# Attention's output projection from split fp32r operands in place of f32 ones

## What was changed

`cx` becomes one [128, 224] buffer. After VectorE has written a quad's `cx`, ScalarE rounds it to fp32r (`cx_hi`) and GpSimd subtracts (`cx_lo = cx - cx_hi`). The weights are loaded into `wo_raw` and split in the first batch, in its steps 12 to 15, by ScalarE (`wo_hi`) and VectorE (`wo_lo`). Each f32 product becomes three fp32r products: hi by hi, hi by lo, lo by hi. The projection waits for `cxlo_done` in place of `cx_done`. In the diff `low_cx` is GpSimd's, `high_cx` and `high_wo` are ScalarE's, `low_wo` and the lines around `cx_done` VectorE's, `out_products` TensorE's. Some buffers share memory to make room (`x2o` and `xn2` in `wo_raw`, `aff8` in `sm`).

```diff
-        wo_sb = sb(st, "wo_sb", [P, DC, D])
+        wo_hi, wo_lo = sb(st, "wo_hi", [P, DC, D], F32R), sb(st, "wo_lo", [P, DC, D], F32R)
+        sb(st, "wo_line", [P, LINE + LINE // 2])
+        cx_hi, cx_lo = sb(st, "cx_hi", [P, NG, QC, P], F32R), sb(st, "cx_lo", [P, NG, QC, P], F32R)
...
-        c_r, cx = sb(st, "c_r", [P, S]), sb(st, "cx", [P, NG, S])
+        c_r, cx = sb(st, "c_r", [P, S]), sb(st, "cx", [P, S])
...
-        x2o, xn2 = sb(st, "x2o", [QP, QC, D]), sb(st, "xn2", [QP, QC, D])
+        wo_raw = sb(st, "wo_raw", [P, 2 * QC, D])
+        x2o, xn2 = wo_raw[0:QP, 0:QC], wo_raw[0:QP, QC:2 * QC]
...
-                            sp.dma_start(wo_sb[:], wo).then_inc(att_in, 16)
+                            sp.dma_start(wo_raw[:], wo).then_inc(att_in, 16)
...
+                def low_cx(b, q):
+
+                    hold(cxhi_done, NG * b + q + 1)
+                    nc.gpsimd.tensor_tensor(cx_lo[:, q, :, 0:QP], cx[:].rearrange("p (c n) -> p c n", c=QC), cx_hi[:, q, :, 0:QP],
+                                            ALU.subtract).then_inc(cxlo_done, 1)
...
                         if not last:
                             if t in (2, 4):
                                 sines(b + 1, t // 2 - 1)
+                        if t % HG == 0:
+                            if t >= 2 * HG:
+                                low_cx(b, t // HG - 2)
+                            elif not first:
+                                low_cx(b - 1, t // HG + 2)
...
                 def end():
+                    low_cx(B - 1, NG - 2)
+                    low_cx(B - 1, NG - 1)
                     root(B - 1, 1, 2 * B)
...
+                def high_cx(b, q):
+
+                    act.wait_ge(cx_done, NG * b + q + 1)
+                    if q == 0:
+                        after(act, rest_made, R_USES * (b - 1) + R_Y + QC)
+                    nc.scalar.activation(cx_hi[:, q, :, 0:QP], cx[:].rearrange("p (c n) -> p c n", c=QC), ACT.Copy).then_inc(cxhi_done, 1)
+
+                def high_wo(k):
+                    act.wait_ge(att_in, 32)
+                    nc.scalar.activation(wo_hi[:, k], wo_raw[:, k], ACT.Copy).then_inc(wohi_done, 1)
...
                         if t % HG == 0:
+                            if t >= 2 * HG:
+                                high_cx(b, t // HG - 2)
+                            elif not first:
+                                high_cx(b - 1, t // HG + 2)
                             if t >= HG:
                                 copy_parts(b, t // HG - 1)
                             elif not first:
                                 copy_parts(b - 1, NG - 1)
+                        if first and t >= H - DC:
+                            high_wo(t - (H - DC))
...
                 def end():
+                    high_cx(B - 1, NG - 2)
                     copy_parts(B - 1, NG - 1)
                     for u in range(LEAD):
                         ...
+                    high_cx(B - 1, NG - 1)
...
                     dve.wait_ge(r_copied, NG * b + q + 1)
-                    if q == 0:
-                        after(dve, rest_made, R_USES * (b - 1) + R_Y + QC)
-                    nc.vector.tensor_tensor(cx[:, q], o_ps[:, 0:S], c_r[:], ALU.mult).then_inc(cx_done, 1)
+                    after(dve, cxlo_done, NG * b + q)
+                    nc.vector.tensor_tensor(cx[:], o_ps[:, 0:S], c_r[:], ALU.mult).then_inc(cx_done, 1)
+
+                def low_wo(k):
+                    dve.wait_ge(wohi_done, k + 1)
+                    nc.vector.tensor_tensor(wo_lo[:, k], wo_raw[:, k], wo_hi[:, k], ALU.subtract).then_inc(wolo_done, 1)
...
+                        if first and t >= H - DC:
+                            low_wo(t - (H - DC))
...
+                def out_products(o, q, qc):
+
+                    nc.tensor.matmul(o, cx_hi[:, q, qc, 0:QP], wo_hi[:, q, :], start=(q == 0), stop=False)
+                    nc.tensor.matmul(o, cx_hi[:, q, qc, 0:QP], wo_lo[:, q, :], start=False, stop=False)
+                    return nc.tensor.matmul(o, cx_lo[:, q, qc, 0:QP], wo_hi[:, q, :], start=False, stop=(q == NG - 1))
...
                         if qc == 0:
-                            pe.wait_ge(att_in, 32)
+                            pe.wait_ge(wolo_done, DC)
                             pe.wait_ge(ahead_free, F_USES * (B if last else b + 3))
-                            pe.wait_ge(cx_done, NG * (b + 1))
+                            pe.wait_ge(cxlo_done, NG * (b + 1))
...
-                        mm = nc.tensor.matmul(w_ps[0:QP, :], cx[:, q, qc * QP:qc * QP + QP], wo_sb[:, q, :],
-                                              start=(q == 0), stop=(q == NG - 1))
+                        mm = out_products(w_ps[0:QP, :], q, qc)
...
-                        pe.wait_ge(att_in, 32)
-                    pe.wait_ge(cx_done, NG * b + quads[-1] + 1)
+                        pe.wait_ge(wolo_done, DC)
+                    pe.wait_ge(cxlo_done, NG * b + quads[-1] + 1)
...
-                        mm = nc.tensor.matmul(m_ps[qc][0:QP, 0, :], cx[:, q, qc * QP:qc * QP + QP], wo_sb[:, q, :],
-                                              start=(q == 0), stop=(q == NG - 1))
+                        mm = out_products(m_ps[qc][0:QP, 0, :], q, qc)
...
```

More of the change, by code:

```diff
@@ L655, in attend @@
         lmax, lsum = sb(st, "lmax", [QP, QC]), sb(st, "lsum", [QP, QC])
-        aff8 = [sb(st, f"aff8_{j}", [BE, S]) for j in range(2)]
+        aff8 = [sm[0:BE, j, 0, 0:S] for j in range(2)]
         top_v, top_i = sb(st, "top_v", [BE, TOPK]), sb(st, "top_i", [BE, TOPK], U32)
@@ L679, in attend @@
         pv_done, cx_done = sem("pv_done"), sem("cx_done")
+        cxhi_done, cxlo_done, wohi_done, wolo_done = sem("cxhi_done"), sem("cxlo_done"), sem("wohi_done"), sem("wolo_done")
         lsub_done, lexp_done, aff_done = sem("lsub_done"), sem("lexp_done"), sem("aff_done")
@@ L850, in body @@
                                 sines(b + 1, t // 2 - 1)
+                        if t % HG == 0:
[3 more added lines that the diff above has]
+                                low_cx(b - 1, t // HG + 2)
+                        if not last:
                             if t == 6:
@@ L1298, in logits @@
                 def logits(b):
+                    pe.wait_ge(att_in, 32)
                     pe.wait_ge(rest_free, R_USES * b + R_LOGIT + 1)
```

## What the kernel has to compute

```python
def _L0_xattn_ref(query, key, value, mask, W_q, W_k, W_v, W_o):
    ...
    attn = jax.nn.softmax(scores, axis=-1)
    ctx = jnp.einsum('bhqk,bhkd->bhqd', attn, V)
    ctx = ctx.transpose(0, 2, 1, 3).reshape(b, -1, D_MODEL)
    return jnp.einsum('bsd,ed->bse', ctx, W_o)
...
x = x + jnp.tanh(g_xattn[0]) * _L0_xattn_ref(_layernorm(x, axis=-1), ctx_1024, ctx_1024, mask_Bx1xSxS2_ik0, L0_xattn_W_q, L0_xattn_W_k, L0_xattn_W_v, L0_xattn_W_o)
x = x + jnp.tanh(g_ffn[0]) * _L0_ffn_ref(_layernorm(x, axis=-1), L0_ffn_gate_w, L0_ffn_w_gate, L0_ffn_w_up, L0_ffn_w_down)
```

## Baseline

| what | value |
|---|---|
| median of 3 runs | 1772.78 us (1771.05 to 1773.83) |
| the profiled execution's own time | 1771.65 us |
| its span in the profile | 1769.9 us |
| granted TensorE clock, mean | 0.981 of full |
| TensorE busy | 1702.7 us (96%) |
| VectorE busy | 1037.8 us (59%) |
| ScalarE busy | 834.9 us (47%) |
| GpSimd busy | 234.2 us (13%) |
| busy from 426 to 485 us (59 us, about one batch) | TensorE 58.81, VectorE 52.59, ScalarE 48.77, GpSimd 17.19 us |
| `project_out`, f32, 128x512 (L1262) | 112 TensorE records, mean 592 ns |
| `project_last`, the same (L1275) | 16 TensorE records |

### Profiler output for the unedited kernel

How to read it: one execution, slowest core, us unless ns; L and a number is a source line. 1 busy time by engine, 2 the same in 40 slices (tenths; PEclk the granted TensorE clock), 3 DMA queues, 4 the chain that set the end, 5 groups by cost and what they waited for, 6 DMA issues and landing times.

```text
span 1769.9 us, 28536 instructions
## 1 busy us (share of the span) xinstructions
PE 1702.7 (96%) x10502; PEld 1515.3 (86%) x10502; DVE 1037.8 (59%) x1779; ACT 834.9 (47%) x1490; POOL 234.2 (13%) x306
## 2 busy tenths in 40 slices
PE   7999999999999999949999999999999999999995
PEld 6898898778877887628999999999999999999995
DVE  6666567888898889744535435345354354453541
ACT  3232225878887788714424334344244243342430
POOL 0000001222233223120002002020020020100101
PEclk9999999999999999968999999999999999999998
DMA  7554546766665666224335335344353353443421
GB/s 256 211 204 177 209 157 214 189 161 182 181 187 158 177 186 177 68 95 144 108 108 149 107 107 148 107 123 132 107 146 102 103 154 112 115 135 110 119 95 21
DMA packets 76797, 253.85 MB, mean 143 GB/s; under 512 B 11136, under 2 KB 11136, under 8 KB 75424
## 3 DMA queue, kind: packets, MB, share of 16 engines
q1 hardware_dynamic: 64704, 218.48, 38.6%
q0 software_dynamic: 12000, 34.14, 8.2%
HBM read 189.14 MB, written 52.43 MB: 136 GB/s over the span
## 4 chain that ended last, share of the span: by engine, by line
PE 54%; POOL 0%; issue 0%; DMA 0%; DVE 0%; DVEq 0%; ACT 0%; POOLq 0%
PE gu_ps L1667 12%; PE gu_ps L1666 12%; PE gu_ps L1665 12%; PE y_ps L1684 6%; PE y_ps L1682 6%; PE y_ps L1683 6%; PE y_ps L1693 1%; PE gu_ps L1651 1%; POOL out L1528 0%; DMA xg<-xn_rows,both_i 0%; POOL xg L1518 0%; DVE y_cols L1627 0%; PE gu_ps L1711 0%; DVE y_sb L1605 0%; DVEq L1476 0%
## 5 line engine op out<-in xcount | busy, mean ns | idle before, releaser
L1665 PE MATMUL gu_ps<-xs_hi,ws_hi 128*128 128x448 f32 x1024 | 371.1, 362 | 1.4 <-DVE xs_lo L1600 1.4
L1667 PE MATMUL gu_ps<-xs_hi,ws_lo 128*128 128x448 f32 x1024 | 372.4, 364 | 0.0
L1666 PE MATMUL gu_ps<-xs_lo,ws_hi 128*128 128x448 f32 x1024 | 372.1, 363 | 0.0
L1595 DVE TENSOR_TENSOR ws_lo<-w_raw,ws_hi 128x1024 fp32r<-128x1024 f32 x189 | 231.8, 1227 | 185.1 <-ACT ws_hi L1547 183.5
L1547 ACT ACTIVATE ws_hi<-w_raw 128x1024 fp32r<-128x1024 f32 x189 | 198.4, 1050 | 146.6 <-PE y_ps L1684 146.6
L908 ACT ACTIVATE sm<-sm,least 112x752 f32<-112x752 f32 x256 | 234.0, 923 | 4.8 <-DVE least L1022 4.7
L1022 DVE CUSTOM_DVE_ANT_0 sm<-m_ps,mq 112x752 f32<-112x752 f32 x256 | 229.4, 932 | 3.1 <-PE m_ps L1322 1.7
L1338 PE MATMUL t_ps<-cst,sm 112*128 112x112 f32 x1536 | 216.6, 264 | 3.5 <-ACT e_t L915 1.7
L1338 PEld LDWEIGHTS t_ps<-cst,sm 112*128 112x128 f32 x1536 | 176.4, 142 | 43.1 <-issue 27.8
L1665 PEld LDWEIGHTS gu_ps<-xs_hi,ws_hi 128*128 128x128 f32 x1024 | 192.5, 188 | 15.1 <-issue 1.7
L1666 PEld LDWEIGHTS gu_ps<-xs_lo,ws_hi 128*128 128x128 f32 x1024 | 193.0, 188 | 14.3
(11 more groups left out here) (159 smaller groups left out, 2430.5 us busy)
## 6 DMA issues: line engine op xcount, KB each, us to landing
w_raw<-wstream SPq DMA_DIRECT2D x192, 512.0 KB
ks<-k_split SPq DMA_DIRECT2D x192, 192.0 KB, 3.4
k_split<-k_split SPq DMA_DIRECT2D x32, 768.0 KB, 3.3
v_rows<-v_out SPq DMA_DIRECT2D x16, 768.0 KB, 4.9
vs<-v_rows SPq DMA_DIRECT2D x16, 768.0 KB, 6.8
c_raw<-ctxT SPq DMA_DIRECT2D x7, 1504.0 KB, 10.8
qs<-q_hi POOLq DMA_DIRECT2D x64, 112.0 KB, 3.0
mq_raw<-maskq SPq DMA_DIRECT2D x7, 656.2 KB, 6.4
```

The source lines that it names most:

```text
L1595: nc.vector.tensor_tensor(w_lo[s][:], w_raw[s][:], w_hi[s][:], ALU.subtract).then_inc(wlo_done[s], 1)
L1665: nc.tensor.matmul(o, w_hi[s][:, w], xs_hi[:, c], start=(c == 0), stop=False)
L1666: nc.tensor.matmul(o, w_hi[s][:, w], xs_lo[:, c], start=False, stop=False)
L1667: mm = nc.tensor.matmul(o, w_lo[s][:, w], xs_hi[:, c], start=False, stop=(c == DC - 1))
```

## On the chip

Slower: a run takes 0.95% more time than it did.

The changed kernel took 1789.45 us, the median of 4 runs (1789.14 to 1791.0), against 1773.3 us for the kernel before. The ratio is 1.0095 with a 95% interval of 1.0079 to 1.0111: about 16 us slower, where 1776 us was forecast with a range from 1767 to 1783.

The account below looks back on a forecast made before the run. TensorE was taken to bound the attention batches after the first. The terms -0.7 (seven batches), +1.5 (weights' split) and +1 us (last batch) made +1.8, with 1.5 us for VectorE's waits +3.3: 1776 us, range 1767 to 1783.

Parts of the forecast that it names:

- The weights' split costs 1.5 us once: First batch: four subtractions of some 0.6 us on VectorE, four copies on ScalarE and the wait for the weights' load, 1.5 us.
- The products save 1.4 us per batch: Projection on TensorE: 24 fp32r products take 5.5 us against 6.88 us for sixteen f32 records, 10 us less over seven batches.
- TensorE waits about 1.3 us in each of seven batches for GpSimd's last low part: Projection start: GpSimd does the next queries' rotation before the last low part, so TensorE starts 1.3 us late in seven batches.
- VectorE's further waits cost 1.5 us in all: Behind the projection, where VectorE is dense: some of each batch's 0.1 us gain may go into waits for it, 1.5 us.
- The last batch costs 1 us: Last two quads: ScalarE and GpSimd now stand between VectorE and TensorE, 1.1 us more each, less 1.2 us of faster products.
- The rival, GpSimd's low part in time and 1766 us: GpSimd's order is looser than read, its low part comes in time, 9 us of gain stay; faster by over 0.2%: 0.17.

## Looking back

### Why the prediction was wrong

The kernel took 1789.45 us, not 1776. The main cause is the first batch: VectorE waits four times, 7.7 us in all, for ScalarE's rounded weights, at a point where its own masks (the instructions that take a head's scores from PSUM) are queued behind. TensorE then waits 5.7 us for those masks, and its granted clock falls to 0.58 and 0.59 of full in two stretches of 4 us. With only the four subtractions put one step later the kernel took 1780.56 us, 8.9 us less.

- **The weights' split costs 1.5 us once: wrong by a factor of seven, and this is the step that failed.** It was priced as engine work, four subtractions and four copies and perhaps a wait for the load. The load was no matter (landed in at most 5.9 us, issued at 329.5 us, first used at 341.48 us). But VectorE's subtraction stands ahead of the masks of its step, ScalarE's copy behind the exponentials of the same step, and that loop of waits was priced at nothing. Measured from the last masks before the split to those of the next batch's start, the split lost 10.2 us. With the subtractions one step later, the same work lost 2.1 us there. (Of the 8.9 us between the two kernels' times, 1.8 us in the profiled executions is something else: a stretch at half clock ahead of the split, from 318 to 325 us, that one trace has and the other lacks.)
- **The products save 1.4 us per batch: right in kind, too high in size.** The fp32r products of 512 columns start 0.23 us apart (0.229 forecast), but they come in three stretches, and each stretch's second product starts 0.29 or 0.30 us behind its first. The 24 products took 5.84 us (5.5 forecast), the sixteen f32 records 6.97 us (6.88): 1.13 us saved per batch.
- **TensorE waits about 1.3 us in each of seven batches for GpSimd's last low part, because the rotation stands ahead of it: right for six.** It waited 1.21 to 1.23 us in six batches, and not in the last, which has no rotation. The low part took 0.66 us where 0.57 was forecast. With the low part put ahead of the rotation the kernel took 1783.52 us, 5.9 us less; the same edit took a VectorE instruction out of the low part's way.
- **VectorE's further waits cost 1.5 us in all: too small.** A batch lost 1.14 us (without a single step of 1.45 us) where it was forecast to gain 0.1 us. What was missed is that GpSimd's new work makes VectorE's instructions beside it longer: the mask conversion 944 to 1403 ns, the sum of the rotated queries 1093 to 1469 ns, the normalisation of x2 543 to 719 ns. One of them, the normalisation of x_t (552 to 678 ns), is not beside a low part: the low part pushes two GpSimd additions of 3.8 us in all back until they run beside it. That this is on the path was shown by moving two of the four low parts to other steps, on top of the two reorderings named above: 1776.54 to 1768.36 us. The masks of batches 1 to 7 account for 4.3 us of that; the trace with the moved parts again lacks the half-clock stretch of 1.8 us.
- **The last batch costs 1 us: about right.** From the last mask to the end the tail added 0.5 us, though the last quad's products began 1.28 us behind their `cx`.
- **The rival, GpSimd's low part in time and 1766 us:** with the subtractions one step later and the last low part ahead of the rotation, GpSimd was in time and the kernel took 1776.54 us, since the lengthened instructions, 1.0 us per batch, ate the gain. It came to 1768.36 us only with most of that out of the way too.

The Trainium skill, page "SBUF — State Buffer", section "Who interferes with whom", has a reason for the lengthening: VectorE with two SBUF inputs, or in a two-port mode, and GpSimd want the same pair of ports, and one blocks until the other is through. The trace agrees with that to 0.14 us: the query sum ended at 381.40 + 1.47 = 382.87 us, so without delay it would have begun 1.09 us earlier, at 381.78, and GpSimd's low part ended at 381.92 us. VectorE's masks, which read PSUM, kept their length (932 ns before, 931 after).

The single step of 1.45 us is mostly clock: TensorE ran at 0.54 of full speed from 537.2 to 539.9 us, which is 1.2 us. With all three edits made a batch gains 0.7 us, not the 1.13 us by which TensorE's products are shorter. 0.40 us goes behind the second stretch of products, where TensorE now waits for VectorE's masks, and up to 0.3 us at the mask conversion (1204 against 944 ns), which together is somewhat more than the gap. What stays open is what lowers the clock at 318 and at 537 us in some traces and not in others, and how much of the lengthening is the low parts' own and how much that of the GpSimd work they push back.

### What to carry to other kernels

When one engine's instruction is put ahead of its main work and waits for another engine, ask at what point of its own list that engine makes the operand, in the same step or the one before. A wait of a microsecond in an engine's list stops everything behind it, and moving the consumer one step later (the same work) brought the cost of the weights' split from 10.2 to 2.1 us. When two traces are compared, look first whether both have the same stretches at half clock: one such stretch, of 7 us, made 1.8 us of difference between kernels here that no edit explains. Before GpSimd is given elementwise work because it is 13% busy, look at which VectorE instructions run at that moment: if they work from SBUF to SBUF, both engines' time counts. Look also at what GpSimd's own next instruction, now later, will run beside.

### What the runs showed of the hardware

- A pause of 2.6 us in TensorE's stream was followed by a granted clock of 0.58 over the next stretch, half speed in one 2 us slice of it (346 to 348 us). So a short stall in a full-speed stage can cost more than half its length again: 5.4 us of added waits came with up to 3.4 us of slower work. A pause of this size is not the only thing in front of a fall: at 537.2 us the clock fell to 0.54 for 2.7 us behind a wait of 0.42 us, and behind an equal wait at 656.37 us it did not.
- A GpSimd subtraction of 0.66 us on 128x224 added 0.38 us to a VectorE sum of 896 columns and 0.35 us to two normalisations of 512 columns, and took 0.90 us itself beside the latter. Together with a second GpSimd instruction right behind it, it added 0.46 us to a conversion of 1500. VectorE's masks, which read PSUM, kept their mean of 0.93 us. A VectorE instruction's duration in the profile includes the time in which it was held up; it does not show as idle.
- One f32 product of 512 columns takes 0.86 us (two records of 0.43 us), an fp32r product 0.23 us behind another, so three fp32r products are about 0.8 of the f32 one. With the slower start of each stretch 1.13 us of 6.97 us per batch was left to gain, which two waits and the lengthened VectorE instructions were enough to turn into a loss.
